# Fused attention and mixture-of-experts kernel: the product with spread routing weights moved to GpSimd, layer 3's diagonal steps narrowed, instruction orders remade

### What is the reference?

```python
L, H, NH, NKV, HD, FF, E, K = (4, 128, 16, 4, 64, 256, 8, 2)
def _attention(x, wq, wk, wv, wo, cos, sin, causal_bias):
    ...
    scores = jnp.einsum('bhqd,bhkd->bhqk', q, k) / jnp.sqrt(jnp.asarray(HD, x.dtype))
    scores = scores + causal_bias
    attn = jax.nn.softmax(scores, axis=-1)
    out = jnp.einsum('bhqk,bhkd->bhqd', attn, v)
    ...
def _moe(x, wr, wg, wu, wd):
    ...
    comb = jnp.sum(jax.nn.one_hot(topi, E, dtype=x.dtype) * topv[..., None], axis=-2)
    for e in range(E):
        h = jax.nn.silu(x @ wg[e]) * (x @ wu[e])
        out = out + comb[..., e:e + 1] * (h @ wd[e])
    return out
for l in range(L):
    h = _rms(x, ln1_w[l])
    h = _attention(h, wq[l], wk[l], wv[l], wo[l], cos, sin, causal_bias)
    x = jnp.clip(res + h, -100.0, 100.0)
    h = _rms(x, ln2_w[l])
    h = _moe(h, wr[l], wg[l], wu[l], wd[l])
    x = jnp.clip(res + h, -100.0, 100.0)
```

### Which lines change?

Three things change. The product of the gated values with the spread routing weights ("Hf") is issued by GpSimd in place of VectorE, with the same operands. In layer 3 a step whose key tile is the j-th of the four on the diagonal (j of 1 to 3, and not the second key tile of all) leaves out the first 32 x j queries of each head in its mask, scores, exponential, sum and value products: these queries lie ahead of all its keys. Of layer 3's 48 steps 20 are narrowed: 4 to 384 columns, 8 to 256 and 8 to 128. The scheduler's estimates, leads and slack are replaced, so that the instructions of every engine in the four layers stand in another order. The numbers of the leads, and some estimates of transfers, are left out below.

```diff
@@ -63,6 +63,11 @@
 def on_diagonal(k, n, t, kt):
     return kt >= TPC * ROW[n] if k else kt + 1 == key_tiles(k, n, t)
 
+
+
+def seen_from(k, n, t, kt):
+
+    return OWN * max(0, kt - TPC * ROW[n]) if k and kt > 1 else 0
 
 
 STEPS = [[(n, t, kt) for n in range(HEADS) for t in range(QT[k]) for kt in range(key_tiles(k, n, t))] for k in range(2)]
@@ -339,19 +344,19 @@
 BETWEEN = {"scalar": 20, "vector": -9}
 FIXED = {("tensor", "Row", "S"): 229, ("tensor", "Row", "V"): 866, ("tensor", "Row", "Dn"): 3552, ("tensor", "Row", "U"): 866,
          ("scalar", "Row", "Nd"): 450, ("vector", "Row", "Nb"): 600, ("vector", "Row", "Nc"): 335,
-         ("tensor", "W"): 711, ("tensor", "S"): 458, ("tensor", "V"): 432, ("tensor", "D"): 216, ("vector", "D"): 1325, ("tensor", "O"): 440, ("tensor", "J"): 111,
+         ("tensor", "W"): 711, ("tensor", "D"): 216, ("vector", "D"): 1325, ("tensor", "O"): 440, ("tensor", "J"): 111,
          ("scalar", "Nd"): 450, ("scalar", "Zd"): 450, ("vector", "Ni"): 480, ("vector", "Zi"): 580, ("scalar", "Ge"): 140, ("scalar", "Wa"): 1800,
          ("vector", "Wb"): 2080, ("vector", "Gr"): 1990, ("vector", "Gb"): 850, ("sync", "Aw"): 6300, ("land", "Aw"): 3700, ("sync", "Ew"): 1300, ("land", "B"): 4300}
 REACH = {("tensor", "scalar"): 36, ("tensor", "vector"): 36, ("tensor", "gpsimd"): 157, ("scalar", "tensor"): 52, ("scalar", "vector"): 31,
          ("scalar", "gpsimd"): 77, ("scalar", "scalar"): 33, ("vector", "tensor"): 54, ("vector", "scalar"): 33, ("vector", "gpsimd"): 79,
          ("vector", "vector"): 33, ("gpsimd", "tensor"): 54, ("gpsimd", "scalar"): 33, ("gpsimd", "vector"): 33, ("gpsimd", "gpsimd"): 77}
-ARRAY_TURN, ARRAY_REFILL = 95, {False: 104, True: 50}
+ARRAY_TURN, ARRAY_FILL = {False: 203, True: 142}, {False: 105, True: 44}
 TABLE_LOAD, PORT_WAIT = 1300, 1300
 ENGINES = ("tensor", "scalar", "vector", "gpsimd", "sync")
 
 
 def streamed(times, columns):
-    return times * (columns * STREAM + 4 * (columns < CH))
+    return times * (max(columns, CH // 2) * STREAM + 4 * (columns < CH))
 
 
 def base_name(name):
@@ -405,7 +410,7 @@
             waiting[engine[i]].append(i)
 
     def turn(i):
-        return ARRAY_TURN if mode is not None and engine[i] == "tensor" and is_narrow[i] != mode else 0
+        return ARRAY_TURN[is_narrow[i]] if mode is not None and engine[i] == "tensor" and is_narrow[i] != mode else 0
 
     def vacant(i):
 
@@ -414,7 +419,8 @@
         return min(at) if at else (float("inf"), None)
 
     def begin(i):
-        return max(ready[i], free[engine[i]] + turn(i), vacant(i)[0] if i in takes else 0)
+        fill = ARRAY_FILL[is_narrow[i]] if engine[i] == "tensor" else 0
+        return max(ready[i] + fill, free[engine[i]] + turn(i), vacant(i)[0] + fill if i in takes else 0)
 
     done = 0
     while done < len(keys):
@@ -432,9 +438,7 @@
             bank, (item, whole, readers) = vacant(i)[1], takes[i]
             taken[item], held[bank] = (bank, held[bank][0]), takes[i]
         if e == "tensor":
-            idle = at - free[e] - turn(i) > 150
-            until = at + (ARRAY_REFILL[is_narrow[i]] if idle or turn(i) else 0) + occupied[i]
-            mode = is_narrow[i]
+            until, mode = at + occupied[i], is_narrow[i]
         elif e == "scalar" and needs[i] is not None and needs[i] != loaded:
             until, loaded = at + TABLE_LOAD + occupied[i], needs[i]
         elif shares[i] and pool[0] <= at < pool[1]:
@@ -462,31 +466,30 @@
...
-PORT = ("K", "Wb", "R", "Zb", "X", "Nb", "Zr")
-NETWORK_SLACK = {"tensor": 104, "scalar": 192, "vector": 175, "gpsimd": 0, "sync": 20097}
...
+PORT = ("K", "Wb", "R", "Zb", "X", "Nb", "Zr", "Hf", "Nc")
+NETWORK_SLACK = {"tensor": 207, "scalar": 174, "vector": 182, "gpsimd": 47, "sync": 2102313}
...
-NETWORK_TURNING = 9447
+NETWORK_TURNING = 5516
@@ -876,15 +879,16 @@
             start = [("scalar", ("Si", expert))]
         values = [("scalar", ("W", l, 2 * ROW[n] + 1))] if n in FIRST else []
         early = [("scalar", ("J", 0, EARLY_HEADS - 1))] if l == 0 and n == 0 and t < 2 and kt == 0 else []
+        seen = 1 - seen_from(k, n, t, kt) / P
         if on_diagonal(k, n, t, kt):
-            stage("scalar", ("Sz", l, n, t, kt), 520, back("scalar", "S", 2), *start)
+            stage("scalar", ("Sz", l, n, t, kt), 92 + 428 * seen, back("scalar", "S", 2), *start)
             start = [("scalar", ("Sz", l, n, t, kt))]
-        stage("tensor", ("S", l, n, t, kt), 430, ("land", ("J", l, n)) if kt == 0 else None, back("scalar", "S", 2), *start)
-        stage("scalar", ("S", l, n, t, kt), 480, ("tensor", ("S", l, n, t, kt)), back("tensor", "V", PLACES), released(x - PLACES) if x >= PLACES else None)
+        stage("tensor", ("S", l, n, t, kt), streamed(2, CH * seen), ("land", ("J", l, n)) if kt == 0 else None, back("scalar", "S", 2), *start)
+        stage("scalar", ("S", l, n, t, kt), 52 + 428 * seen, ("tensor", ("S", l, n, t, kt)), back("tensor", "V", PLACES), released(x - PLACES) if x >= PLACES else None)
         end = kt + 1 == key_tiles(k, n, t)
         if kt:
-            stage("gpsimd", ("S", l, n, t, kt), 1225, ("scalar", ("S", l, n, t, kt)), tile("tensor", "D", 2) if kt == 1 else None)
-        stage("tensor", ("V", l, n, t, kt), 480, ("scalar", ("S", l, n, t, kt)), tile("vector", "O", 2) if kt == 0 else None, *values, *early)
+            stage("gpsimd", ("S", l, n, t, kt), 60 + 1165 * seen, ("scalar", ("S", l, n, t, kt)), tile("tensor", "D", 2) if kt == 1 else None)
+        stage("tensor", ("V", l, n, t, kt), 432 * seen, ("scalar", ("S", l, n, t, kt)), tile("vector", "O", 2) if kt == 0 else None, *values, *early)
         if end:
             stage("tensor", ("D", l, n, t), 480, ("gpsimd" if kt else "scalar", ("S", l, n, t, kt)), ("tensor", ("V", l, n, t, 0)))
             stage("vector", ("D", l, n, t), 2130, ("tensor", ("D", l, n, t)), ("tensor", ("V", l, n, t, kt)))
@@ -938,15 +942,15 @@
         w, g, part = n // 2, HALVES * l + b, width(l) / CH
         x = BLOCK_AT[l, b]
         if f == 0:
-            stage("sync", ("B", w), 400, ("land", ("Gd", g)), ("vector", ("Hf", 2 * spread_before(w) + 1)) if spread_before(w) is not None else None)
+            stage("sync", ("B", w), 400, ("land", ("Gd", g)), ("gpsimd", ("Hf", 2 * spread_before(w) + 1)) if spread_before(w) is not None else None)
             stage("land", ("B", w), 2900, ("sync", ("B", w)))
         stage("tensor", ("Ug", n), streamed(3, width(l)), ("gpsimd", ("El", w)), ("vector", ("Nl", NORM_AT[l, 1, b])),
               ("scalar", ("Si", n - 2)) if step_before_unit(n) is None else ("scalar", ("S", *ALL_STEPS[step_before_unit(n)])), last.get(("tensor", "Uu")))
         stage("tensor", ("Uu", n), streamed(3, width(l)), ("tensor", ("Ug", n)), *ring("tensor", ("Uu", n), ("Uu", n)))
         stage("scalar", ("Si", n), 50 + 430 * part, ("tensor", ("Ug", n)), ("tensor", ("Y", gate_before(n))) if n >= GATES else None)
         stage("vector", ("Hw", n), 68 + 536 * part, ("scalar", ("Si", n)), ("tensor", ("Uu", n)))
-        stage("vector", ("Hf", n), 68 + 536 * part, ("vector", ("Hw", n)), ("land", ("B", w)))
-        stage("tensor", ("Y", n), 10 + 853 * part, ("vector", ("Hf", n)))
+        stage("gpsimd", ("Hf", n), 60 + 1165 * part, ("vector", ("Hw", n)), ("land", ("B", w)))
+        stage("tensor", ("Y", n), 10 + 853 * part, ("gpsimd", ("Hf", n)))
         if e == 0 and f == 0:
             ring("tensor", ("Ug", n), ("Y", g))
 
@@ -1253,6 +1257,10 @@
         def step(l, n, t, kt):
             return STEP_AT[l, n, t, kt]
 
+        def by_head(columns, seen):
+
+            return columns.rearrange("p (h n) -> p h n", h=GQ)[:, :, seen:]
+
         def steps_of(l, n):
 
             k = kind_of(l)
@@ -1730,7 +1738,13 @@
                     elif T > 1:
                         g_.wait_ge(s_dn, T - 1)
                     before = total if kt > 1 else prob[:, (x - 1) % PLACES, :]
-                    g.tensor_tensor(total, before, prob[:, x % PLACES, :], ALU.add).then_inc(s_su, 1)
+                    seen = seen_from(kind_of(l), n, t, kt)
+                    g.tensor_tensor(by_head(total, seen), by_head(before, seen), by_head(prob[:, x % PLACES, :], seen), ALU.add).then_inc(s_su, 1)
+                elif what == "Hf":
+                    n = i[0]
+                    g_.wait_ge(s_hw, n + 1)
+                    g_.wait_ge(s_wb[n // 2 % SPREADS], 16 * loads(n // 2, SPREADS))
+                    g.tensor_tensor(gate_of(n), gate_of(n), spread[:, n // 2 % SPREADS, 0:width(n // UNITS)], ALU.mult).then_inc(s_hf, 1)
                 elif what == "Zero":
 
                     j = i[0]
@@ -1978,7 +1992,8 @@
                     a.wait_ge(s_pv, x + 1)
                     if x >= PLACES:
                         a.wait_ge(*released(x - PLACES))
-                    act(prob[:, x % PLACES, :], psS[:, x % 2, :], ACT.Exp, scale=float(HD) ** -0.5).then_inc(s_ex, 1)
+                    seen = seen_from(kind_of(l), n, t, kt)
```

(41 more changed lines are left out.)

### What did one profiled run look like?

How to read it: one execution, slowest core, us unless ns; L and a number is a source line. 1 busy time by engine, 2 the same in 40 slices (tenths; PEclk the granted TensorE clock), 3 DMA queues, 4 the chain that set the end, 5 groups by cost and what they waited for, 6 DMA issues and landing times. The chain is left out here.

```text
span 1493.8 us, 34980 instructions; the slowest of 8 cores (1476.4 to 1493.8 us)
## 1 busy us (share of the span) xinstructions
PE 1356.0 (91%) x13427; PEld 953.0 (64%) x13427; DVE 1092.6 (73%) x1961; ACT 840.5 (56%) x1583; POOL 818.5 (55%) x660
## 2 busy tenths in 40 slices
PE   5899999977989999989989999989999999898876
PEld 3455455446767767766767778766777776665545
DVE  6777777569897758688897857698898646586635
ACT  5278666746546455753645555754656554454544
POOL 3234000055667488953567488952689984244751
PEclk9799999989999999999999999999999999798988
DMA  4456203044622341444523241541524204252202
GB/s 120 65 117 131 42 2 68 22 103 92 144 61 74 91 100 27 97 107 118 115 58 94 71 101 27 113 121 47 127 70 99 68 5 121 60 157 63 54 3 64
DMA packets 99860, 120.26 MB, mean 81 GB/s; under 512 B 25080, under 2 KB 67648, under 8 KB 99696
## 3 DMA queue, kind: packets, MB, share of 16 engines
q1 hardware_dynamic: 99440, 117.97, 34.1%
q10 hardware_dynamic: 256, 0.07, 0.0%
HBM read 47.70 MB, written 2.33 MB: 33 GB/s over the span
## 5 line engine op out<-in xcount | busy, mean ns | idle before, releaser
L1733 POOL TENSOR_TENSOR xw<-xw,prob 128x512 f32<-128x512 f32 x284 | 367.3, 1293 | 67.2 <-ACT prob L1981 38.2
L1981 ACT ACTIVATE prob<-psA 128x512 f32<-128x512 f32 x480 | 273.3, 594 | 230.8 <-PE psA L2381 176.4
L2402 PE MATMUL psA<-prob,vv 128*32 128x128 f32 x7680 | 252.8, 277 | 4.0 <-DVE inner L2854 2.9
L2402 PEld LDWEIGHTS psA<-prob,vv 128*32 128x32 f32 x7680 | 205.3, 111 | 44.9 <-issue 35.1
L2380 PE MATMUL psA<-qs,ks 128*128 128x512 f32 x480 | 211.8, 441 | 15.7 <-DMA qs<-mrow 10.9
L2351 PE MATMUL psA<-ks,qs 128*128 128x512 f32 (+3 forms) x624 | 191.0, 387 | 16.9 <-DVE mxq L2735 5.6
L2381 PE MATMUL psA<-qs,ks 128*128 128x512 f32 x480 | 192.8, 402 | 0.0
L1733 POOL TENSOR_TENSOR xw<-prob 128x512 f32<-128x512 f32 x92 | 118.5, 1288 | 131.3 <-ACT prob L1981 108.1
L2631 DVE TENSOR_REDUCE mxp<-psA 128x1 f32<-128x1024 f32 x128 | 151.7, 1219 | 48.7 <-PE psA L2192 47.4
L2738 DVE TENSOR_REDUCE mxp<-psA 128x1 f32<-128x512 f32 (+2 forms) x244 | 154.1, 682 | 28.3 <-PE psA L2351 27.6
L1767 POOL TENSOR_TENSOR el<-est,eh 128x512 fp32r<-128x512 f32 x56 | 76.9, 1375 | 164.9 <-ACT eh L2045 160.1
(11 more groups left out here) (226 smaller groups left out, 2436.9 us busy)
## 6 DMA issues: line engine op xcount, KB each, us to landing
qs<-qt SPq DMA_DIRECT2D x96, 256.0 KB, 4.6
rbp<-rab SPq DMA_DIRECT2D x96, 192.0 KB, 3.6
spread<-routing_weights SPq DMA_DIRECT2D x48, 256.0 KB, 4.4
est<-in_L_ffn_wg SPq DMA_DIRECT2D x56, 128.0 KB, 2.7
est<-in_L_ffn_wu SPq DMA_DIRECT2D x56, 128.0 KB, 3.2
ed<-in_L_ffn_wd SPq DMA_DIRECT2D x56, 128.0 KB, 2.9
qs<-qs SPq DMA_DIRECT2D x24, 256.0 KB, 4.9
rbp<-rab SPq DMA_DIRECT2D x32, 128.0 KB, 2.3
```

Source lines behind the costliest of these rows:

```text
L1733: g.tensor_tensor(total, before, prob[:, x % PLACES, :], ALU.add).then_inc(s_su, 1)
L1981: act(prob[:, x % PLACES, :], psS[:, x % 2, :], ACT.Exp, scale=float(HD) ** -0.5).then_inc(s_ex, 1)
L2402: ins = mm(psO[T % 2][h * QD:(h + 1) * QD, e * P:(e + 1) * P], vv[:, kt, v0:v0 + QD], prob[:, x % PLACES, h * P:(h + 1) * P], start=(kt == ...
```

### How long did it take before?

| | |
|---|---|
| median of 3 runs | 1496.72 us (1494.29 to 1609.13) |
| profiled execution, its own time | 1495.61 us |
| span of its slowest core | 1493.8 us (others 1476.4 to 1492.1) |
| busy: TensorE | 1356.0 us (91%), 13427 matmuls |
| busy: VectorE | 1092.6 us (73%), 1961 instructions |
| busy: ScalarE | 840.5 us (56%), 1583 instructions |
| busy: GpSimd | 818.5 us (55%), 660 instructions |
| TensorE by stretch: 0 to 350, 350 to 1200, 1200 to 1494 us | 309.2, 799.4, 247.4 us busy |

### What happened to the run time?

Run time went up by 0.75%.

The changed kernel is 0.75% slower: 1506.8 us at the median (1503.25 to 1628.12, 20 runs) against 1497.1 us (1492.16 to 1609.13), ratio 1.0075 with a 95% interval of 1.0057 to 1.0092. In some executions of any of these kernels the cores of one die show a lower granted clock and the time is some per cent longer; every ratio compares the others alone. The prediction had said 1483 us, 14 us less instead of 10 us more; the time lies just outside its range.

What follows compares the result with a forecast made beforehand. TensorE was taken to bound the kernel, with a tail of chained dependences. From 1496.7 us, 8 came off for narrowing and 8 for remade orders, 2 were added for later products: about 1483 us, range 1460 to 1506.

Steps and rivals of the forecast that it cites:

- the orders at 8 us gained: Remade instruction orders, with VectorE freed: about 8 us won from TensorE's idle time, less 2 us for later products.
- TensorE's idle time is all that an order can win: Remade orders can only win TensorE's idle time: about 50 us from 350 to 1200 us and 46 after.
- saves nothing directly and hides elsewhere its later end: Spread-weight product moved to GpSimd: almost nothing saved directly, its later end hidden behind other units in most places.
- a wait of 2.3 us: TensorE's whole wait for the spread-weight product on VectorE, given as why removing it there saves almost nothing directly.
- 0.4 to 0.6 us later for each product: Spread-weight product on GpSimd: each ends about 0.4 to 0.6 us later.
- The way to a slower kernel: GpSimd's queue holds products back; down projections wait about 1 us on a third of 112 units: about 1528 us; over 2% slower 0.12.
- 8 us on the path: Narrowing 20 of layer 3's 48 attention steps: 8 us saved on the path.
- 11 us of shorter matmuls: Layer 3's narrowed steps on TensorE: score products some 5 us shorter, value products at most 6 us.
- 11 x 1.29 = 14 us: GpSimd's work shed by layer 3's narrowed steps, 14 us, in a tail that waits on chains.

### Why was the prediction wrong?

Seven kernels besides the one before were measured: the three parts of the change (the remade instruction orders, the product moved to GpSimd, layer 3's steps narrowed) by themselves and in most combinations (not the product on GpSimd with full-width steps in the remade orders), "old orders" being those of the kernel before. Each core's trace is divided at one place, the addition that ends layer 2's first half of experts ("the mark"); the same instructions stand behind it in every kernel. Means of the eight cores of each profiled run:

| kernel | ratio | to the mark, us (TensorE idle) | behind it, us (TensorE idle) |
|---|---|---|---|
| before | 1 | 1272.2 (91.2) | 213.8 (45.1) |
| steps narrowed, old orders | 0.9906 | 1272.7 (91.9) | 202.2 (43.0) |
| product on GpSimd, old orders | 1.0124 | 1287.1 (103.7) | 218.6 (46.6) |
| both operations, old orders | 1.0081 | 1291.9 (106.5) | 206.2 (45.3) |
| remade orders alone | 1.0154 | 1283.7 (89.7) | 229.4 (57.8) |
| remade orders, steps narrowed | 1.0063 | 1284.1 (90.9) | 217.3 (54.0) |
| changed kernel | 1.0075 | 1283.6 (91.3) | 216.0 (53.2) |
| changed kernel, old orders behind the mark | 0.9996 | 1284.7 (91.7) | 206.7 (45.8) |

These are single executions. The two kernels with the product on GpSimd in the old orders have the same instructions and orders ahead of the mark and still differ there by 4.8 us; the four with remade orders agree within 1.1 us.

**The main cause is the remade orders.** With the product on VectorE and full-width steps they took 1518.47 us where the kernel before took 1495.09 (ratio 1.0154, 23 us). Narrowing gave back 0.91% (1.0154 to 1.0063), and moving the product changed 0.12%, less than its uncertainty; that makes 1.0075, the changed kernel. The prediction had put the orders at 8 us gained, a figure without a source of its own, by the argument that TensorE's idle time is all that an order can win. That is the step that failed: the same idle time can also be lost, and an order can lengthen the busy time too.

What the orders and the product cost does not add up. With the product on VectorE the remade orders cost some 1.5% (1.0154 against 1, and with narrowed steps 1.0063 against 0.9906). With it on GpSimd and the steps narrowed they cost nothing in all (1.0075 against 1.0081): ahead of the mark they win, because the old orders suffer from the moved product, and behind it they lose 9.8 us (216.0 against 206.2). The fastest of all these kernels has neither: old orders, product on VectorE, narrowed steps, 1481.26 us.

**Behind the mark** the remade orders add 15.6 us alone (229.4 against 213.8), 12.7 of it idle time of TensorE (57.8 against 45.1). Put back there alone, in the changed kernel, the old orders took the time from 1.0075 to 0.9996 of before, and that end from 216.0 to 206.7 us. The loss sits in layer 3's attention: from the end of layer 2 to the last scaled attention output the changed kernel takes 109.6 us and the one with the old orders there 94.3, while the stretches on either side of it are 2.8 and 3.2 us shorter in the changed kernel (means of eight cores). Behind the mark TensorE waits 11.4 us for the scaled attention output in a core of the changed kernel, and 7.0 us in one with the old orders there:

```profile
PE psA L2447 <- DVE att L2706: 11.4, 7, 3.1
```

```profile
PE psA L2575 <- DVE att L2834: 7.0, 6, 1.5
```

Each of these waits follows a tile's row of sums on GpSimd, the denominator and the reciprocal; that the old orders put more other work beside them is argued and not shown. These waits are 4.4 us of the 7.4 us by which TensorE's idle time differs there. The granted clock is lower too: from 1351.5 us to the end, with 109.56 us of 154 busy, it was 0.81 in the changed kernel, and 0.88 with the old orders over the same work (100.64 of 138.8), both means between full speed at 2.4 GHz and its lower level of 1.2 GHz:

```profile
1351.50:1505.50 154.00, 109.56 (x1194) 81.48 (x1192) 70.28 (x169) 64.37 (x142) 68.95 (x74) 0.81 0.22 53
```

```profile
1356.30:1495.10 138.80, 100.64 (x1183) 74.56 (x1182) 69.35 (x167) 61.43 (x137) 67.78 (x73) 0.88 0.21 50
```

The first is the changed kernel's table of windows, the second that of the one with the old orders there. About the same matmuls (1194 and 1183 recorded) are busy 9 us longer in the first; busy time times granted clock is 89 us in both, so the lower clock accounts for these 9 us, as an estimate. By the Trainium skill ("TensorE: Matmul & The Clock Gate", Part 1) the array's clock is throttled by default and activity releases it; these two rows agree in so far as the one with more idle time (44.4 us against 38.2) has the lower clock. The remade orders also load ScalarE's tables 8 times behind the mark in place of 6, at 1.28 us each.

**Ahead of the mark** the remade orders cost 11.5 us with the product on VectorE and 11.4 with it on GpSimd, and TensorE's idle time there does not grow (91.2, 89.7 and 91.3 us): it is busy longer. Some 3.4 us of it have passed before layer 0's first value products (349.3 against 346.0 us), 8.3 behind them. Part of it can be worked out. TensorE changes between products with narrow stationary tiles (values and denominators, 32 columns) and all others 330 times ahead of the mark in the remade orders and 292 times before (378 and 344 times in all). In the kernel before, between 400 and 1250 us, a matmul of 512 columns is followed by another wide one after 234 ns and by a narrow one after 327 ns, in the median; back to wide takes 203 ns against 111 between wide ones of 128 columns. The timeline of TensorE shows it, start and duration in us:

```profile
1205.18 0.40 PE L2380 MATMUL psA<-qs,ks 128*128 128x512 f32 x1
1205.42 0.40 PE L2381 MATMUL psA<-qs,ks 128*128 128x512 f32 x1
1205.74 0.65 PE L2402 MATMUL psA<-prob,vv 128*32 128x128 f32 x16
```

That is 0.24 us from wide to wide and 0.32 to narrow. At about 0.09 us a change, 38 more are an estimated 3.4 us of the 11. A lower granted clock is another part: the mean from layer 0's first value products to the mark is 0.989 in the kernel before and 0.983 in the remade orders alone, which over 930 us is at most 6 us. Neither was changed by itself, so this split is argued and not shown, and the 3.4 us ahead of the first value products stay unexplained.

**The product.** The prediction said that moving it saves nothing directly and hides elsewhere its later end. Said of the old orders this was wrong: there it costs 1.24% (1514.47 against 1495.09 us), 14.9 us of it ahead of the mark, where TensorE's idle time grows by 12.5 us. The slip was to read a wait of 2.3 us as slack, and to price the move by the operation's duration alone, 0.4 to 0.6 us later for each product. From the end of the product with the up projection to the end of this one it was 2.22 us before and 4.36 us after the move (means over all cores and units): 2.1 us later, of which the longer operation is only 0.35 and the wait in GpSimd's queue 1.8. So in the slowest core the down projections wait 11.5 us for it, and 8.8 us more of TensorE's idle time stand behind the product with the up projection, which itself comes later. In the remade orders, with the steps narrowed, the same move makes each product 0.5 us later (3.44 to 3.96 us). The remade orders do hide it: with them the product is worth 1.0063 on VectorE and 1.0075 on GpSimd. So the changed kernel's front buys that tolerance (1283.6 us against 1287.1 and 1291.9 in the two kernels that have the product on GpSimd in the old orders) at the price of the 11.5 us above, and moving the product gives nothing in return: 84 us less of VectorE's busy time bought no time where TensorE is busy 95 of 100 us. The way to a slower kernel that the prediction named, products held up in GpSimd's queue, is true of the old orders and not of the changed kernel, where TensorE waits 1.0 us for them.

The product takes 1294 ns on GpSimd and took 925 ns in the mean on VectorE, where the product of the same size that reads PSUM took 682. The Trainium skill ("GPSIMD Engine Reference", 4.1 Engine selection) advises VectorE for elementwise work and calls GpSimd about twice as slow with two inputs; against the 682 ns that agrees, against the mean of 925 it is 1.4 times. That mean has two parts. Over the eight cores of the kernel before, the 370 full-width products during which GpSimd ran nothing took 690 ns (695 at most), the 275 during which it ran for over half the time 1301 ns, and all 235 above 1000 ns met an instruction of GpSimd. The Trainium skill ("GPSIMD Engine Reference", 8. Key points) says that GpSimd shares its SBUF interfaces with VectorE and that they contend where VectorE reads two inputs from SBUF; this agrees.

**The narrowing.** The prediction put 8 us on the path, from about 11 us of shorter matmuls. The size was too small: it measured 14 us in the old orders (0.9906; 11.6 us of it behind the mark) and 0.91% in the remade ones. The 11 us of matmuls fit: TensorE's busy time in layer 3's score and value products fell by 4.8 us each. What it left out as a time on the path is GpSimd's sums, 11 x 1.29 = 14 us in its own words. In the kernel before, seven additions of about 1.29 us stand one behind the other ahead of the last tile's denominator, and TensorE, through with that tile's value products, waits 1.90 us for the last. The last three of them measured 1.01, 0.73 and 0.46 us when narrowed, and the sums of layer 3 took 52.0 us before and 39.9 us then. The chain that ended last held 30.0 us of them on every core, and 14.0 us in the mean after. But TensorE waited only 2.7 us less for them, and its idle time behind the mark fell by 2.1 us of the 11.6. Both kinds of work became shorter in every kernel with narrowed steps, so what each is worth alone is open.

### What carries over to other kernels?

When orders are remade together with operations, test them apart: the operations in the old order, and the new order with the old operations. An order is fitted to durations and engines; a small wait in it is no sign of slack. Moving an operation that TensorE had waited 2.3 us for cost 1.24% here, where it ended 2.1 us later and most of that was its wait in the other engine's queue; in orders made for it, the move cost nothing measurable. And where no engine is full, price a change both by the busiest engine's work and by the links of the chain of waits: here TensorE's matmuls and GpSimd's additions shrank together, and the first alone had been counted.

### What did the runs show of the hardware?

Two things had not been expected. A change of TensorE between wide stationary tiles and 32-column ones shows as about 0.09 us in the starts of its matmuls, either way. And GpSimd's additions do shrink with their width even where it is split in four strided pieces: 1.29, 1.01, 0.73 and 0.46 us for 512, 384, 256 and 128 columns in the last tile. The recorded durations of the second score matmul of a step, 298 and 292 ns with 256 and 128 columns, suggest that narrowing below 256 gives TensorE nothing, but these matmuls overlap. In the changed kernel with the old orders behind the mark, the second matmul of a step starts 118 ns after the first with 256 columns and 62 ns with 128 (medians), so the narrower one does free TensorE sooner. The durations in the changed kernel:

```profile
L2399 PE MATMUL psA<-qs,ks 128*128 128x256 f32 x8 | 2.4, 298 | 0.0
L2399 PE MATMUL psA<-qs,ks 128*128 128x128 f32 x8 | 2.3, 292 | 0.0
```
